# Softmax attention: a batch's output steps in every second step of the next batch

**Trace summary.** One profiled execution on the slowest core, in us unless ns is written; L12 is line 12 of the kernel. 1 busy time (PEld: TensorE's weight loads), 2 busy tenths in 40 slices (PEclk: granted clock), 3 DMA queues, 4 the chain that ended last, 5 costly groups with the idle time before them and its releaser, 6 DMA issues.

```text
span 1411.8 us, 22821 instructions
## 1 busy us (share of the span) xinstructions
PE 1262.9 (89%) x8548; PEld 599.6 (42%) x8548; DVE 740.5 (52%) x1503; ACT 955.2 (68%) x1428; POOL 438.8 (31%) x368
## 2 busy tenths in 40 slices
PE   5769998999789899799889989898899999979998
PEld 2446555565546566556512122222222222235665
DVE  2237787878669898878700224212411230056776
ACT  4214444434187777333399988898899989958885
POOL 4414554555034344575560000000000000034552
PEclk9889999999899999999989999999999999999999
DMA  8896889987210000023111111111000000000001
GB/s 250 139 121 116 130 146 144 140 134 119 25 42 1 1 1 1 1 70 124 61 41 44 38 31 30 31 31 31 23 23 23 23 23 23 1 1 1 31 31 61
DMA packets 74148, 81.45 MB, mean 58 GB/s; under 512 B 8368, under 2 KB 62256, under 8 KB 74032
## 3 DMA queue, kind: packets, MB, share of 16 engines
q1 hardware_dynamic: 74032, 79.93, 28.8%
HBM read 54.73 MB, written 25.17 MB: 57 GB/s over the span
## 4 chain that ended last, share of the span: by engine, by line
PE 30%; ACT 12%; issue 9%; POOL 4%; DVE 4%; SPq 0%; DMA 0%; ACTq 0%; POOLq 0%; DVEq 0%
PE psum L1721 10%; ACT prob L1758 10%; PE psum L1709 5%; PE psum L1261 4%; POOL prob L1513 4%; PE psum L1231 3%; PE psum L1744 2%; DVE x L384 2%; PE psum L1241 1%; PE psum L1730 1%; PE psum L1737 1%; PE psum L979 0%; PE psum L1249 0%; PE psum L1221 0%; ACT gate L1282 0%
## 5 line engine op out<-in xcount | busy, mean ns | idle before, releaser
L1758 ACT ACTIVATE prob<-psum 128x1024 f32<-128x1024 f32 x512 | 477.0, 1172 | 33.7 <-PE psum L1709 33.3
L1721 PE MATMUL psum<-prob,v_all 128*32 128x512 f32 x2048 | 280.5, 620 | 0.0
L1709 PE MATMUL psum<-q_stack,k_stack 51*128 51x512 f16 x1024 | 183.7, 394 | 29.2 <-ACT prob L1758 11.5
L1777 DVE COPY oT<-psum 128x512 f32<-128x512 f32 x32 | 22.1, 692 | 288.0 <-PE psum L1721 288.0
L1709 PEld LDWEIGHTS psum<-q_stack,k_stack 51*128 51x128 f16 x1024 | 42.1, 93 | 292.2 <-ACT prob L1758 263.0
L1358 POOL TENSOR_TENSOR hidden<-gate 128x512 f32<-128x512 f32 x64 | 74.8, 1168 | 274.3 <-ACT gate L1282 269.4
L959 PE MATMUL psum<-xT,w_first 128*128 128x512 f16 x512 | 121.3, 382 | 9.7 <-ACT gate L1000 5.1
L1169 POOL TENSOR_TENSOR total<-total,square_h 128x512 f32<-128x512 f32 x56 | 81.8, 1461 | 128.0 <-ACT square_h L1020 126.1
L718 DVE TENSOR_TENSOR scored<-psum,decay 128x512 f32<-128x512 f32 x128 | 85.5, 683 | 25.8 <-PE psum L558 25.4
L460 POOL TENSOR_TENSOR tq_diff<-tq_mag,tq_raw 128x512 f32<-128x512 bf16 x8 | 9.4, 1169 | 284.5 <-DVE tq_mag L451 284.5
L525 PE MATMUL psum<-xT,w_qkvu 128*128 128x512 f32 x128 | 69.5, 675 | 10.2 <-DMA w_qkvu<-in_w_qkvu 10.1
(11 more groups left out here) (185 smaller groups left out, 2196.0 us busy)
## 6 DMA issues: line engine op xcount, KB each, us to landing
parts_dram<-parts SPq DMA_DIRECT2D x32, 384.0 KB, 3.2
q_stack<-parts_dram SPq DMA_DIRECT2D x96, 128.0 KB, 8.9
k_stack<-parts_dram SPq DMA_DIRECT2D x96, 128.0 KB, 9.6
parts_dram<-parts SPq DMA_DIRECT2D x32, 256.0 KB, 2.8
q_stack<-parts_dram SPq DMA_DIRECT2D x96, 64.0 KB, 2.1
k_stack<-parts_dram SPq DMA_DIRECT2D x96, 64.0 KB, 2.1
xT<-in_xT SPq DMA_DIRECT2D x8, 512.0 KB, 8.5
x<-in_x SPq DMA_DIRECT2D x4, 1024.0 KB, 12.1
```

What stands on the lines that cost most here:

```text
L1709: m = e.matmul(pairs[r][:, h * N:(h + 1) * N], A.k_stack[head_rows(h), s, pair, kb * P:(kb + 1) * P], A.q_stack[head_rows(h), s, pair, th ...
L1721: m = e.matmul(bank[OUT_BANK][j * HP:(j + 1) * HP, :], v_all[:, b * TB + kb, unit * HU + j, :], A.prob[:, n % 3 * 2 + j // 2, j % 2 * N:(j ...
L1758: e.activation(A.prob[:, buf, :], pairs[k % 3][:, :], ACT.Exp, scale=SCORE_SCALE).then_inc(signals["a_exp"], 1)
```

**Timings so far.**

- time, median of 3 (lowest to highest): 1412.29 us (1412.2 to 1415.85)
- the profiled execution: its time, its span: 1413.56 us, 1411.8 us
- PE (TensorE) busy: 1262.9 us, 89%
- ACT (ScalarE) busy: 955.2 us, 68%
- DVE (VectorE) busy: 740.5 us, 52%
- POOL (GpSimd) busy: 438.8 us, 31%
- exps of attention, line 1758: 512, 477.0 us busy, 33.7 us idle before them
- mean granted TensorE clock: 0.958 of full speed

**Computes.**

```python
q, k, v = rope(x @ Wq.T + bq), rope(x @ Wk.T + bk), x @ Wv.T + bv
scores = jnp.einsum('bgqtd,bgsd->bgqts', q, k) / math.sqrt(QDIM)
attn = jax.nn.softmax(scores, axis=-1)
out = jnp.einsum('bgqts,bgsd->bgqtd', attn, v)
out = out.transpose(0, 3, 1, 2, 4).reshape(b, s, HID)
return out @ Wo.T + bo
...
x = _layernorm(x + _L1_attn_ref(x, ...), axis=-1)
```

**Modification.** The output steps of a batch (turn_out, project, ln) go into a list of their own, "outputs". In a step of the loop, a waiting normalize goes first; only where none waits and the step's number is odd, one output step is taken. Before, normalizes and output steps stood in one list, first in first out, and one of them was taken in every step. The output steps of the last batch follow at the end, as before.

```diff
-            steps, later = [], []
+            steps, later, outputs = [], [], []
...
                 if step[0] == "normalize" and step[1] % NU == NU - 1 and step[2] == 1:
                     b = step[1] // NU
-                    later.append(("turn_out", b, 0))
+                    outputs.append(("turn_out", b, 0))
                     for i in range(TB):
                         if i + 1 < TB:
-                            later.append(("turn_out", b, i + 1))
-                        later.append(("project", b, i))
+                            outputs.append(("turn_out", b, i + 1))
+                        outputs.append(("project", b, i))
                     if b < B - 1:
-                        later.append(("ln", b))
+                        outputs.append(("ln", b))
...
                 if later:
                     do_later()
+                elif outputs and n % 2:
+                    steps.append(outputs.pop(0))
                 if n >= 2:
                     steps.append(("weigh", n - 2))
...
             while later:
                 do_later()
-            return steps
+            return steps + outputs
```

**Outcome.** Run time stayed within half a per cent, down by 0.43%.

| | before | after |
|---|---|---|
| time, median of 20 (lowest to highest) | 1412.65 us (1410.07 to 1420.01) | 1407.80 us (1400.12 to 1412.52) |
| ratio to before, 95% interval | | 0.9957 (0.9942 to 0.9973) |
| the profiled execution: its time, its span | 1413.56 us, 1411.8 us | 1401.06 us, 1399.3 us |
| first and last exp of attention start at | 710.1, 1231.8 us (521.7 us apart) | 706.8, 1220.9 us (514.1 us apart) |
| exps of attention: busy, idle before them | 477.0, 33.7 us | 476.8, 26.1 us |

The change makes the kernel faster by 0.43% (0.27 to 0.58%), about 6 us, where 14 us were forecast. The profiled execution was one of the fastest of the twenty. In it attention's exps span 7.6 us less, which is what their idle time fell by; its first exp also comes 3.3 us earlier, in a part of the kernel that the change doesn't touch.

The account below looks back on a forecast made before the run. ScalarE was taken to bound attention where left alone, the PE its output stretches. About 10.5 us from the pairs and 3 to 4 us of the other idle time gave 1412.3 - 14 = 1398 us, range 1392 to 1405 us.

Parts of the forecast that it names:

- spreading the pairs: In the output stretches, each turn_out and project pair gets four steps; about 10.5 us gained after the normalizes' cost.
- ScalarE bounds attention where it is left alone: In attention's plain steps, ScalarE needs 1.85 us for two exps, the PE 1.53 us when it catches up.
- the PE bounds the output stretches: With a turn_out or project in every step, two steps' exps take 4.50 us where ScalarE needs 3.69 us.
- The pairs' excess of 19.4 us over ScalarE shrinks to 4.3 us: In the output stretches, the PE's excess over ScalarE falls from 0.81 to 0.18 us a pair, over 24 pairs.
- four normalizes in a stretch instead of two: In each stretch the PE bounds, more normalizes fall; their share, less what buffered scores absorb, costs 4 to 5 us.
- Of the 11.6 us of idle time beside the pairs 3 to 4 us go: At quantizing steps sharing bank 7 and around the layer norm: 3 to 4 us saved, no normalize queuing behind the norm.
- All of it lies on the path to the end: The whole 14 us gain in attention shortens the kernel, since the next stage waits for all of attention.
- The way to a slower time: Pairs still cost 0.81 us; one more output step per batch meets a quantizing step, 1.5 us each: 1417 us; slower 0.03.

**Why the direction was right and the size wrong.**

The direction held: the kernel is faster, 0.9957 of before (0.9942 to 0.9973). The size did not: 14 us were forecast, 1398 us in a range of 1392 to 1405, and the median is 1407.8 us. In what follows, an output stretch is the run of steps in which a finished batch's turn_outs, projects and norm stand among the scores and exps of the next batch; its head is its first steps, and a pair is one turn_out and one project. Steps are counted from the batch's first. Over all of attention the exps waited 33.7 us before, nearly all of it for the PE, and 26.1 and 29.0 us in two traces after.

**The main cause of the outcome.** The forecast rested on spreading the pairs, worth 10.5 us by it. In a stretch that the PE bounds, each normalize costs 1.02 us on top of the pairs, and so the spread gained 3 to 6 us, counted in the exps' idle time from a kernel with the other half of the change alone (32.2 us; 26.1 and 29.0 us with the spread). That other half, normalizes first and one output step still in every step, is worth little: that kernel took 0.9982 of before. It clears the queue behind the layer norm, where the exps' idle time fell from 9.9 to 1.5 us (1.3 and 3.4 us in the two traces after). But it hands most of this back: a normalize that had stood behind the norm now stands in step 18, behind a quantizing step on VectorE, and an output step follows it on bank 7, which costs the exps 5.0 us with that half alone and 5.8 us in both traces after. The spread's gain lies at two places. The pairs and normalizes outside the heads cost 12.1 us, against 14.5 us with the other half alone and 13.6 us before. The heads fell from 9.4 to 5.9 us; with the other half alone they stayed at 9.4 us. Some 1.5 us of the heads' gain are the clock's, by an estimate from the two heads of each trace after: the exps waited 3.7 us at the one where the granted clock fell to the 1.2 GHz level and 2.2 us at the other, and in the kernel before it fell at both. What kept it up is open.

In the kernel before, the chain behind a norm reads so in the timeline, with a window's line for the clock:

```profile
881.14 2.67 DVE L384 TENSOR_SCALAR x<-x,mv,rstd 128x256 f32<-128x256 f32 x8
...
883.73 0.25 DVE L1783 RECIPROCAL recip<-psum 128x16 f32<-128x16 f32 x1
884.01 0.42 DVE L1787 TENSOR_TENSOR attended<-psum,recip 128x256 f32<-128x256 f32 x1
...
884.50 0.61 PE L422 MATMUL psum<-tq_mag,group_ones 128*128 128x512 bf16 x1 [0.85 <-DVE attended L1787]
...
885.89 1.12 PE L1730 MATMUL psum<-const,oT 128*128 128x128 f32 x4 [0.78 <-DVE tq_scale L435]
...
886.93 1.94 PE L1721 MATMUL psum<-prob,v_all 128*32 128x512 f32 x8
...
889.45 1.94 ACT L1758 ACTIVATE prob<-psum 128x1024 f32<-128x1024 f32 x2 [3.50 <-PE psum L1709]
```

```profile
885.00:888.00 3.00, 2.22 (x13) 0.92 (x12) 1.38 (x3) 0.95 (x2) 0.00 (x0) 0.50 0.00 0
```

The divide waits for the eight instructions of the norm, the quantizing matmul waits for the divide, and the next normalize waits for the quantizing step. On this chain the granted clock is 0.50 as well, so that the second normalize's transposes take 1.12 instead of 0.63 us and the matmuls of a weighing step 1.94 instead of 1.06 us: of the 3.50 us, 1.63 us are PE waits and about 1.4 us the clock's. In the kernel after, the exps behind the same norm wait 0.68 us, in ScalarE's timeline:

```profile
910.36 3.77 ACT L1760 ACTIVATE prob<-psum 128x1024 f32<-128x1024 f32 x4
914.82 23.94 ACT L1760 ACTIVATE prob<-psum 128x1024 f32<-128x1024 f32 x26 [0.68 <-PE psum L1711]
```

The granted clock was 0.50 there too (from 912 to 915 us), so the clock alone did not make the long wait.

Point by point:

- *ScalarE bounds attention where it is left alone, and the PE bounds the output stretches.* Right. In the third stretch after, eight steps repeat every 16.15 us, and the PE's work in them adds up to 16.14 us. A kernel with output steps in only three of eight steps, placed away from the quantizing steps, brought the exps' idle time to 11.5 us and the kernel to 0.9855 of before.
- *The pairs' excess of 19.4 us over ScalarE shrinks to 4.3 us, and four normalizes in a stretch instead of two cost a net 4 to 5 us, so the pairs give 10.5 us.* **This is the step that failed.** The pair terms were right as the PE's own sums (1.44 us a pair, 1.53 us a plain step), but the normalizes were mis-sized. In a stretch that the PE bounds nothing absorbs them, since the PE has no lead there. Each costs its 0.63 us and a further 0.39 us, in which the PE waits for VectorE's copy of bank 6; twelve of them are 12.2 us, where 4 to 5 us were forecast (in the old order none stood among the pairs). With 1.02 us for one normalize in every eight steps, a pair and its share of the normalize cost 0.69 us after, against 0.81 us before: 24 x 0.12 = 2.9 us instead of 10.5. The idle times outside the heads fell by 1.5 us.
- *Of the 11.6 us of idle time beside the pairs 3 to 4 us go, because no normalize queues behind the norm.* The mechanism was right, the size low: it was worth 6.5 to 8.6 us. With the heads' 3.5 us and the 5.8 us handed back, this remainder gave 4.2 to 6.3 us. That this lies near the forecast is luck: two of its three parts were not in the forecast.
- *All of it lies on the path to the end.* Right: from the first exp to the last, attention took 7.6 and 4.7 us less in the two traces after, as much as the exps' idle time fell.
- *The way to a slower time: every pair still costs 0.81 us, and one more output step per batch meets a quantizing step on bank 7 at 1.5 us each.* Nearly both happened, the first at 0.69 us, the second at 2.06 + 0.84 us in each of two batches. It was right as a mechanism and was kept out of the sum, where its second half belonged: step 19 takes an output step in the new order, and a quantizing step and a normalize stand right before it. That can be read off the list of steps. The kernel is faster all the same, since the gain behind the norm was larger than forecast.

That the meetings on bank 7 are the cause of these waits was shown twice. With the quantizing step put behind the normalize or output step of its step, and nothing else changed, the changed kernel went from 1407.10 to 1397.73 us. And two kernels with the same number of output steps per eight steps, one with the meetings and one without, took 1411.56 and 1393.62 us. Without the meetings the change is still not worth what was forecast: with the quantizing step put behind in the kernel before as well, the two differ by 0.63%, about 9 us.

**What to carry to other kernels.**

Where steps of several kinds share one PSUM bank and one in-order engine empties it, list who stands directly before whom in the new order, and follow that engine's queue back to the instruction that it waits for. One meeting of a normalize with a quantizing step cost the exps 2.9 us here (2.06 + 0.84 us), more than the 2.4 us that halving the density saved at all the pairs outside the heads. Work that is hidden while another engine bounds (here the normalize) has its full price, and the waits of its inputs, once its own engine bounds; price it anew in each stretch. To spread such work, choose the places first (with three output steps in eight steps, even steps instead of odd ones were worth 18 us here), the density second.

**What the runs showed of the hardware.**

- A wait of the PE that is followed by a low clock costs more than its length, and the length alone does not decide whether it is followed by one. At the heads of the first two stretches the PE waits 1.96 or 1.97 us in both traces of the changed kernel. In each trace one of the two waits was followed by a fall to the 1.2 GHz level (granted clock 0.61 and 0.55 over a window of 3 us) and the other by a clock of 1.00; the exps then waited 3.7 and 2.2 us. From the first trace:

```profile
835.64 0.44 PE L1739 MATMUL psum<-const,attended 128*128 128x128 f32 x2 [1.96 <-DVE attended L1789]
970.51 0.44 PE L1739 MATMUL psum<-const,attended 128*128 128x128 f32 x2 [1.97 <-DVE attended L1789]
```

```profile
836.00:839.00 3.00, 3.00 (x17) 0.48 (x20) 0.42 (x1) 1.12 (x3) 0.00 (x0) 0.61 0.14 47
971.00:974.00 3.00, 3.00 (x24) 0.48 (x22) 0.41 (x1) 1.69 (x2) 0.00 (x0) 1.00 0.09 33
```

- At the 1.2 GHz level a group of four fp32 matmuls took 2.08 instead of 1.13 us (granted clock 0.50, with three output steps in eight steps at odd places).
- One program varies more than the change is worth: the changed kernel took 1400.12 to 1412.52 us over 20 executions. Its two traces, from separate runs, differ by 0.010 in mean granted clock, by 2.9 us in attention, and by 2.1 us before it. One trace of each kernel would have credited the change with 12.5 us.
